# GNN with a mixture-of-experts layer: the loads of edge chunks and of running sums carry no bound on their indices

### What does this kernel compute?

```python
def _transformer_conv(x, edge_index, Wq, bq, Wk, bk, Wv, bv, Ws, bs):
    src, dst = (edge_index[0], edge_index[1])
    q = (x @ Wq.T + bq).reshape(N, H, C)
    k = (x @ Wk.T + bk).reshape(N, H, C)
    v = (x @ Wv.T + bv).reshape(N, H, C)
    logits = (q[dst] * k[src]).sum(-1) * (1.0 / np.sqrt(C).astype(np.float32))
    m = jax.ops.segment_max(logits, dst, num_segments=N)
    e = jnp.exp(logits - m[dst])
    denom = jax.ops.segment_sum(e, dst, num_segments=N)
    alpha = e / (denom[dst] + 1e-16)
    msg = v[src] * alpha[..., None]
    out = jax.ops.segment_sum(msg, dst, num_segments=N).reshape(N, HC)
    return out + x @ Ws.T + bs
...
x = x + _L0_gnn_ref(_layernorm(x, axis=-1), edge_index, ...)   # two of these convolutions
x = x + _L0_ffn_ref(_layernorm(x, axis=-1)[None], ...)[0]      # eight experts, each three products
```

### What does the change do?

Three indirect loads lose the two arguments that give a bound on their indices and say that an index past it is no error: the load of edge chunks in the first phase, and the loads of running sums in the node phase and in the expert phase. The gathers of keys and values in the edge phases had no such bound before. The scatters of queries, and the load of the one cut query, keep theirs.

```diff
@@ -274,8 +274,7 @@
                     for i in range(GROUP * g, GROUP * (g + 1)):
                         pool.indirect_dma_start(chunk[:, i, :], None, d["edge_rows"],
-                                                bass.IndirectOffsetOnAxis(chunk_ix[:, i:i + 1], 0),
-                                                bounds_check=SROWS - 1, oob_is_err=False).then_inc(chunk_in[g], 16)
+                                                bass.IndirectOffsetOnAxis(chunk_ix[:, i:i + 1], 0)).then_inc(chunk_in[g], 16)
@@ -774,8 +773,7 @@
                             pool.indirect_dma_start(fin[:, i, :], None, sum_t,
-                                                    bass.IndirectOffsetOnAxis(end_row[:, i:i + 1], 0),
-                                                    bounds_check=EP - 1, oob_is_err=False).then_inc(fin_in[g], 16)
+                                                    bass.IndirectOffsetOnAxis(end_row[:, i:i + 1], 0)).then_inc(fin_in[g], 16)
@@ -1005,8 +1003,7 @@
                             pool.indirect_dma_start(fin[:, i, :], None, sum_t,
-                                                    bass.IndirectOffsetOnAxis(end_row[:, G * p + i:G * p + i + 1], 0),
-                                                    bounds_check=EP - 1, oob_is_err=False).then_inc(fin_in, 16)
+                                                    bass.IndirectOffsetOnAxis(end_row[:, G * p + i:G * p + i + 1], 0)).then_inc(fin_in, 16)
```

### What does the profiler show before the change?

The page is one execution under the profiler, slowest core; times in us unless marked ns, Lnnn a source line. Parts: engine busy times, 40 slices in busy tenths (PEclk is TensorE's granted clock), DMA queues, the critical chain, the costliest instruction groups (busy, mean ns, idle before and its releaser), DMA issues. The chain is left out here.

```text
span 3949.7 us, 47557 instructions
## 1 busy us (share of the span) xinstructions
PE 2607.3 (66%) x13243; PEld 2208.4 (56%) x13243; DVE 2391.5 (61%) x3615; ACT 1124.1 (28%) x2130; POOL 1984.3 (50%) x1958
## 2 busy tenths in 40 slices
PE   2436555556665664356665655656658999999999
PEld 2325444445544543245554444544547899889998
DVE  3236666666666673267667766766655665556555
ACT  6201111111111110011111111111115666666665
POOL 5456766777676655566666666666640000000000
PEclk9756666666566655556556666566658999999999
DMA  9234443444444432234444444444420000000000
GB/s 382 79 88 117 110 113 110 111 112 117 109 112 119 111 86 49 75 97 126 110 120 117 120 115 118 124 119 110 120 72 14 20 3 22 22 11 13 19 10 10
DMA packets 394179, 356.60 MB, mean 90 GB/s; under 512 B 88694, under 2 KB 327436, under 8 KB 394080
## 3 DMA queue, kind: packets, MB, share of 16 engines
q1 hardware_dynamic: 221360, 168.40, 14.1%
q0 software_dynamic: 62896, 125.63, 13.0%
q10 hardware_dynamic: 109824, 61.36, 5.1%
HBM read 246.90 MB, written 108.30 MB: 90 GB/s over the span
## 5 line engine op out<-in xcount | busy, mean ns | idle before, releaser
L542 POOL DMA_INDIRECT kv<-kv_table,ix x1664 | 1718.5, 1033 | 795.5 <-issue 580.4
L553 PE MATMUL kT<-identity,kv 128*128 128x128 f32 x832 | 357.4, 431 | 680.8 <-DMA kv<-kv_table,ix 652.4
L603 DVE TENSOR_TENSOR_SCAN held_q<-mask,held_q,qT 128x512 f32<-128x512 bf16 x208 | 263.9, 1269 | 773.2 <-remote 602.2
L649 ACT ACTIVATE ex<-gap 128x1024 f32<-128x1024 f32 x208 | 219.8, 1057 | 1540.7 <-DVE gap L625 853.1
L553 PEld LDWEIGHTS kT<-identity,kv 128*128 128x128 f32 x832 | 189.5, 228 | 702.9 <-DMA kv<-kv_table,ix 527.3
L575 PE MATMUL outT<-identity,run_v 128*128 128x128 f32 x832 | 312.6, 376 | 318.8 <-ACT rows L660 267.7
L560 PE MATMUL logit<-kq,head_sum 128*128 128x512 f32 x416 | 392.8, 1047 | 81.8 <-DVE gap L625 72.7
L1323 DVE TENSOR_TENSOR hid_lo_x<-full_x,hid_hi_x 128x448 fp32r<-128x448 f32 x448 | 276.0, 622 | 259.1 <-ACT hid_hi_x L1209 253.4
L1209 ACT ACTIVATE full_x<-psH_x,offset_x,scale_x 128x448 f32<-128x448 f32 x448 | 332.0, 741 | 296.2 <-PE psH_x L1064 296.0
L575 PEld LDWEIGHTS outT<-identity,run_v 128*128 128x128 f32 x832 | 217.8, 262 | 351.6 <-ACT rows L660 278.1
L577 PE MATMUL restT<-pick,top 128*128 128x8 f32 x1664 | 382.4, 302 | 2.1 <-issue 2.0
(11 more groups left out here) (209 smaller groups left out, 5337.4 us busy)
## 6 DMA issues: line engine op xcount, KB each, us to landing
running_sums<-rows ACTq DMA_DIRECT2D x208, 288.0 KB
qz<-q_at_starts SPq DMA_DIRECT2D x208, 256.0 KB
mask<-masks SPq DMA_DIRECT2D x416, 128.0 KB
q_at_starts<-zeros SPq DMA_DIRECT2D x16, 1664.0 KB
kv<-kv_table,ix POOLq DMA_INDIRECT x1664
x_sb<-in_x SPq DMA_DIRECT2D x1, 6272.0 KB
kv_table<-proj SPq DMA_DIRECT2D x14, 448.0 KB
x_x<-in_x POOLq DMA_DIRECT2D x7, 896.0 KB, 5.7
```

Source lines behind the costliest of these rows:

```text
L542: pool.indirect_dma_start(kv[:, u, j, 2 * HC * s:2 * HC * (s + 1)], None, kv_t, bass.IndirectOffsetOnAxis(ix[:, u, n:n + 1], 0)).then_inc( ...
L553: pe.transpose(kT[u % 2][:, P * j:P * (j + 1)], kv[:, u, j, 0::2], identity[:, :])
L603: dve.tensor_tensor_scan(held_q[:, h, :], mask[:, u, 0, :], qT[h][:, :], held_q[:, 1 - h, STEP - 1:STEP], ALU.mult, ALU.add).then_inc(q_he ...
```

### How fast was the old version?

| | before |
|---|---|
| time, median of 3 runs | 3940.77 us (3940.28 to 3948.18) |
| the profiled execution's own time | 3951.4 us |
| its span in the trace | 3949.7 us |
| busy: TensorE, VectorE, ScalarE, GpSimd | 2607.3, 2391.5, 1124.1, 1984.3 us |
| mean granted TensorE clock | 0.71 of full speed |
| gathers of keys and values (L542) on GpSimd | 1664, 1718.5 us |
| scatters of queries (L126) | 98, 96.9 us |
| loads of edge chunks (L276) | 49, 50.1 us |
| loads of running sums (L776, L1007) | 49 and 49, 49.5 and 51.2 us |

### What was predicted before the run?

The two edge phases, untouched by the change, were taken to hold most of the span. Gains of 2.5 us (first phase), 1.3 us (node) and 0.4 us (expert) sum to 4.2 us, 0.11%, giving 3936.5 us, range 3927 to 3945 us.

### Did it help?

About level: a run takes 0.31% more time than it did.

The changed kernel takes 3955.33 us in the median (3946.35 to 3969.34, 28 runs) against 3944.84 us (3928.30 to 3954.44, 29 runs) for the kernel before on the same chips: a ratio of 1.0031, 95% interval 1.0022 to 1.0040. It is slower by 10.5 us between the medians, and by about 12 us by the ratio. Its profiled execution took 3957.89 us, span 3956.2 us.

What follows compares the result with a forecast made beforehand.

Steps and rivals of the forecast that it cites:

- A load without a bound is 52 ns shorter: GpSimd's 147 indirect loads: each falls from 1007 to 955 ns, 7.6 us in all, not all of which counts.
- In the first phase the chunk loads are on the path, so 2.5 us come off it: First phase: VectorE waits 12.1 us for chunk loads, GpSimd later 31.0 us for VectorE's rows; 49 times 52 ns gained.
- A gain of 1.3 us in the node phase and 0.4 us in the expert phase: Sums' loads: node phase between 0.4 and 2.5 us, 1.3 taken; expert phase only the first group's seven loads, 0.4 us.
- The way to the other side: Both edge loops: shifted code or timing makes 186.8 us of remote waits 10% longer, 18.7 us; chance of slower 0.11.

### Why was the prediction wrong?

The prediction was 3936.5 us, with a gain of 4.2 us, and 3945 us at most; measured were 3955.33 us. Of the distance 4 us lie in the starting point (3940.77 us there, 3944.84 us in the runs beside the changed kernel). The change itself costs 10.5 us between the medians, about 12 us by the ratio (1.0031, 1.0022 to 1.0040), where a gain was forecast.

The main cause of the outcome: the chunk loads of the first phase, once without a bound, follow each other with so little pause that VectorE's sequencer, which computes addresses and runs the loop, stays stalled beside them: 38 of its steps took about 0.7 us, before the change 5 did, where most take 0.04 to 0.11 us. VectorE's 49 layer-norm statistics take 54.8 us instead of 18.3 us, and the first edge phase starts 16.7 us later (228.6 instead of 211.9 us). With the bound put back on the chunk loads alone the kernel took 3943.45 us, ratio 0.9996 (0.9983 to 1.0009) to the kernel before; with the bound off them alone it had the stall again (53.1 us, first gather at 228.7 us) and took 1.0061 (1.0042 to 1.0081) of the time before. The rest of the trace gives 10.2 us of the 16.7 us back, in stages that vary by several us between executions; why they came out so is open.

- *A load without a bound is 52 ns shorter.* Right: 951 ns instead of 1007 ns, 56 ns. The gain on GpSimd was even larger than forecast: the stretch between two groups of seven fell from 1.62 to 1.10 us as well, and the last chunk load ended at 81.5 instead of 88.1 us.
- *In the first phase the chunk loads are on the path, so 2.5 us come off it.* This is the step that failed. VectorE's wait of 12.1 us for the chunk loads was read rightly as what came last, but the work that runs beside the loads was taken as fixed, without a reason. Before, the statistics ended at 48.2 us, normalisation and the first projections followed, and VectorE then waited 12.1 us for the count that needs the chunks (82.2 us). The slack of the statistics was this wait and some 4 us in which VectorE's next step waited for ScalarE (5.9 us, after the change 1.8 us). They grew by 36.5 us; the slack took up some 16 us of it, the first projections ran about 2 us faster, and the first count began 18.4 us later, at 100.6 us. A gain of 2.5 us came out as a loss of 16.7 us.
- *A gain of 1.3 us in the node phase and 0.4 us in the expert phase, from the shorter loads of running sums.* Not to be seen. In the node phase VectorE's wait for the first sums fell from 10.2 to 3.8 us, but it is not the only thing that orders this phase: the stage took 163.2 us after 162.4 us. With these two loads alone changed the ratio was 0.9996 (0.9983 to 1.0009), from 6.7 us faster to 3.5 us slower, so 1.7 us can be neither seen nor ruled out.
- *The way to the other side.* Slower, about 3955 us, was named as possible by way of longer waits in the edge loops. These did not change (186.8 us in 62 waits before, 187.1 us in 60 after). It was slower for a reason that the prediction did not have, one phase earlier; that 3955 us was measured is chance.

That it is the sequencer and not the vector unit is shown by writing the loop out as 49 instructions with fixed addresses: beside the same loads they took 16.1 us. The Trainium skill's page "SBUF — State Buffer", section "SBUF: two separate sides", says that VectorE and GpSimd contend only for one shared port pair, and that on VectorE's side this takes an instruction in a two-port mode or with two inputs in SBUF. The trace agrees as far as the statistics go, which have one input and were hardly slowed (427 ns each, 416 ns before); in which mode they run no trace here shows. The kernel with the loop written out still gained only 7 us on the changed one: beside the loads the next loops and the steps that wait for semaphores lost time, VectorE up to 8.0 us at a time. That this is the same stall is argued, since no slow sequencer step is recorded there.

That the pause between two groups of seven loads matters is shown by GpSimd doing more, not less: with three idle steps added per group, and the loads still without a bound and 1.25 us apart, the pause was 2.03 us instead of 1.10 us, the statistics took 20.8 us, and the time was 3945.09 us, ratio 0.9996 (0.9984 to 1.0008) to the kernel before. So loads without a bound cost nothing once the pause is long enough. Removing the zero fills of the query table from beside the statistics did not help (56.5 us with the DMA engines busy 0.14 of the time).

Open: whether at equal pauses a load with a bound stalls the sequencer less than one without. The change took 0.5 us from the pause (1.62 to 1.10 us) and also brought the loads closer together (1.31 to 1.25 us), and no run has loads 1.25 us apart with a pause of 1.62 us, nor loads 1.31 us apart with one of 1.10 us. A memset ahead of every chunk load, which was to slow the loads, ran hidden between them and left their rate as it was. What the sequencer waits for in its 0.70 us is not shown by any record.

### What carries over to other kernels?

Indirect loads that GpSimd issues back to back had a cost here for an engine beside it, which no wait for those loads shows; before such loads are made denser, look at what loops run beside them, and whether these already show single sequencer steps of 0.7 us. Work that ends ahead of the wait that comes last stays harmless only as long as the change leaves that work alone. A change in three places is best judged one place at a time: here two were worth nothing that could be measured and the third cost 16.7 us in its phase.

### What did the runs show of the hardware?

While GpSimd issues indirect loads every 1.25 us, many of VectorE's sequencer steps (address arithmetic, branch) take about 0.70 us instead of 40 to 93 ns (38 in the changed kernel), in chains with quick steps between. The kernels before and after show the first such step 3 to 4 us after the loop's start. A stretch of 1.10 us without a load did not end it (changed kernel, each of the five while the loop ran). Stretches of 2.03 and 3.0 us did, and so did one of 1.62 us between loads with a bound, 1.31 us apart; it came back some 6 us after the loads resumed. The instruction itself is hardly slowed (427 ns against 416 ns), the 49 written out without register steps were not either (16.1 us), and the stall does not need busy DMA engines (0.14 of the time).

Not every engine is hit at once: in the changed kernel ScalarE ran a loop of its own beside the same loads until 54 us, and its register steps stayed at 35 to 55 ns. In the kernel with the memset three of ScalarE's steps took 0.69 to 0.72 us, between 46.8 and 50.4 us.

A load with a bound took 1007 ns on GpSimd, one without 951 ns. With the bound there was also more time at the start of a group: the first load came 0.79 us behind the step that writes its indices with the bound (0.95 us in the first group), and 0.27 us without.
